# A tiny vision tower with routed experts: the loop over the steps of the expert stage written out

**Trace summary.** The page is one execution under the profiler, slowest core; times in us unless marked ns, Lnnn a source line. Parts: engine busy times, 40 slices in busy tenths (PEclk is TensorE's granted clock), DMA queues, the critical chain, the costliest instruction groups (busy, mean ns, idle before and its releaser), DMA issues. The chain is left out here.

```text
span 1102.0 us, 25586 instructions
## 1 busy us (share of the span) xinstructions
PE 1011.1 (92%) x7070; PEld 914.2 (83%) x7071; DVE 703.4 (64%) x1702; ACT 635.4 (58%) x2197; POOL 592.8 (54%) x630
## 2 busy tenths in 40 slices
PE   6999689999999999999997995789898898989987
PEld 5878579999999999999996971679797888978987
DVE  3555556666666666666664449667676666766666
ACT  2333447777777777777775433356574554656655
POOL 1444335555555555555554517647675566776656
PEclk9999989999999999999998885799999999999999
DMA  9776000000000000000002100233332233323332
GB/s 337 240 247 232 0 1 2 1 0 0 0 0 0 0 0 0 0 0 0 0 0 77 46 2 16 75 107 117 109 125 87 92 111 100 125 94 116 116 117 88
DMA packets 23152, 76.62 MB, mean 70 GB/s; under 512 B 2810, under 2 KB 5626, under 8 KB 22778
## 3 DMA queue, kind: packets, MB, share of 16 engines
q1 hardware_dynamic: 21016, 70.28, 18.9%
q10 hardware_dynamic: 2018, 5.13, 1.2%
HBM read 70.09 MB, written 5.31 MB: 68 GB/s over the span
## 5 line engine op out<-in xcount | busy, mean ns | idle before, releaser
L1175 POOL TENSOR_TENSOR hidden_lo<-hidden,hidden_hi 128x384 fp32r<-128x384 f32 x216 | 240.4, 1113 | 134.3 <-ACT hidden_hi L1287 132.3
L740 ACT ACTIVATE probs<-attn_ps,neg_max 128x144 f32<-128x144 f32 x576 | 209.1, 423 | 45.5 <-DVE neg_max L801 45.5
L1345 DVE TENSOR_TENSOR silu<-silu,gates 128x384 f32<-128x384 f32 x192 | 126.5, 659 | 99.3 <-ACT silu L1273 54.8
L1287 ACT ACTIVATE hidden_hi<-hidden 128x384 fp32r<-128x384 f32 x216 | 113.2, 524 | 79.7 <-DVE hidden L1316 70.2
L1273 ACT ACTIVATE silu<-g_ps 128x384 f32<-128x384 f32 x216 | 105.2, 487 | 86.2 <-PE g_ps L1215 84.2
L740 ACT ACTIVATION_READ_ACCUMULATOR probs<-attn_ps,neg_max 128x1 f32 x576 | 143.9, 250 | 0.0
L639 PE MATMUL attn_ps<-xn,y 128*128 (+1 forms) x1024 | 141.5, 287 | 0.0
L639 PEld LDWEIGHTS attn_ps<-xn,y 128*128 128x128 f32 x1024 | 135.0, 191 | 3.1
L584 POOL TENSOR_TENSOR probs<-probs,inv_sum 128x1152 f32<-128x1152 f32 x64 | 135.2, 2113 | 0.0
L1316 DVE TENSOR_TENSOR hidden<-silu,u_ps 128x384 f32<-128x384 f32 x216 | 119.6, 554 | 16.8 <-PE u_ps L1215 3.0
L582 POOL TENSOR_TENSOR rest<-probs,inv_sum 128x144 f32<-128x144 f32 x64 | 27.5, 430 | 182.0 <-DVE inv_sum L781 182.0
(11 more groups left out here) (175 smaller groups left out, 2430.7 us busy)
## 6 DMA issues: line engine op xcount, KB each, us to landing
gates<-gates_dram SPq DMA_DIRECT2D x96, 384.0 KB, 4.0
patches<-xp SPq DMA_DIRECT2D x32, 858.0 KB, 4.7
out<-resid ACTq DMA_DIRECT2D x6, 768.0 KB, 3.6
gu_raw<-egu_t SPq DMA_DIRECT2D x1, 2176.0 KB, 8.5
down_raw<-ed_t SPq DMA_DIRECT2D x1, 1088.0 KB, 10.7
gates_dram<-gate_t_sb SPq DMA_DIRECT2D x18, 32.0 KB
wt_sb<-w_tok SPq DMA_DIRECT2D x1, 384.0 KB, 3.9
posb<-pos SPq DMA_DIRECT2D x1, 72.0 KB, 4.4
```

Of the source, the lines that this page charges most:

```text
L740: a = act.activation(probs[:, par, m, t, :], ps[:, 3 * m + g, bass.ts(t % 3, L)], ACT.Exp, bias=neg_max[:, par, m, t:t + 1], accum_out=row ...
L1175: pool.tensor_tensor(hidden_lo[:, s, :], hidden[:, s % 2, :], hidden_hi[:, s, :].bitcast(F32), ALU.subtract).then_inc(hidden_split, 1)
L1287: act.activation(hidden_hi[:, s, :], hidden[:, s % 2, :], ACT.Identity).then_inc(hidden_high, 1)
L1345: dve.tensor_tensor(silu[:, s % 2, :], silu[:, s % 2, :], gates[:, bass.ds(b + s * XC, XC)], ALU.mult).then_inc(gates_free if last else ga ...
```

**Old kernel.**

| what | value |
|---|---|
| median of 3 runs | 1106.46 us (1106.17 to 1106.66) |
| the profiled execution, its own time | 1103.8 us |
| its span | 1102.0 us |
| granted TensorE clock, mean share of full speed | 0.957 |
| TensorE matmuls busy (PE) | 1011.1 us, 92% |
| VectorE busy (DVE) | 703.4 us, 64% |
| ScalarE busy (ACT) | 635.4 us, 58% |
| GpSimd busy (POOL) | 592.8 us, 54% |
| instructions in the profile | 25,586 |
| instruction fetches, queues q14 and q8 | 118 packets, 1.21 MB |

**Task.**

```python
def _swiglu(combined):
    gate, up = jnp.split(combined, 2, axis=-1)
    return jax.nn.silu(gate) * up
...
shared_out = _swiglu(xf @ shared_gate_up.T) @ shared_down.T
affinity = jax.nn.sigmoid(xf @ gate_w.T)
_, sel = jax.lax.top_k(affinity + expert_bias, TOP_K)      # TOP_K = 3 of 16
sel_aff = jnp.take_along_axis(affinity, sel, axis=1)
gating = sel_aff / (sel_aff.sum(axis=-1, keepdims=True) + 1e-09)
combined = jnp.einsum('td,efd->tef', xf, expert_gate_up)
hidden = _swiglu(combined)
expert_out = jnp.einsum('tef,edf->ted', hidden, expert_down)
sel_out = jnp.take_along_axis(expert_out, sel[:, :, None], axis=1)
out = shared_out + jnp.einsum('tk,tkd->td', gating, sel_out)
```

**Patch.** The loop over the steps becomes a loop of the program that writes the kernel, so all six steps are written out on all engines, and what depends on the step alone is a constant. The `If` around each expert stays, and so do the registers that count the units.

```diff
                 def load_used(i):
-                    eng.reg_mov(used, eng.value_load(active[0:1, bass.ds(i, 1)], min_val=0, max_val=2 ** E - 1))
+                    eng.reg_mov(used, eng.value_load(active[0:1, i:i + 1], min_val=0, max_val=2 ** E - 1))
...
-                load_used(0)
-                shared_unit(0)
-                for reg, grows, _ in counters:
-                    if grows:
-                        eng.reg_mov(reg, grows)
-                routed_units(0)
-
-                def later_step(i):
+                for i in range(XSTEPS):
                     load_used(i)
                     shared_unit(i)
                     for reg, grows, _ in counters:
-                        if grows:
+                        if i == 0 and grows:
+                            eng.reg_mov(reg, grows)
+                        elif grows:
                             eng.reg_add(reg, reg, grows)
                     routed_units(i)
 
-                with eng.Fori(1, XSTEPS - 1) as i:
-                    later_step(i)
-                later_step(XSTEPS - 1)
-
             def has_next(i):
 
-                return not isinstance(i, int) or i < XSTEPS - 1
+                return i < XSTEPS - 1
...
-                                     gates_dram[bass.ds(i, 1), e - 1, part].partition_broadcast(D)
+                                     gates_dram[i:i + 1, e - 1, part].partition_broadcast(D)
```

More of the change, by code:

```diff
@@ L1178, in shared_unit @@
                 def shared_unit(i):
-                    base = 0 if isinstance(i, int) and i == 0 else pool.snap(tiles)
+                    base = 0 if i == 0 else pool.snap(tiles)
                     for s in range(XN):
@@ L1231, in unit @@
                 def unit(i, e):
-                    first = isinstance(i, int) and i == 0 and e == 0
+                    first = i == 0 and e == 0
                     base = 0 if first else pe.snap(tiles)
@@ L1319, in shared_unit @@
                 def shared_unit(i):
-                    first = isinstance(i, int) and i == 0
+                    first = i == 0
                     base = 0 if first else dve.snap(tiles)
```

**Estimate beforehand.** TensorE was taken as the bound of the expert stage. Removing VectorE's jumps (10.8 us), between about 6 us and 16.2 us, was taken as 10.5 us, with constant addresses at nothing: 1096.0 us, range 1091 to 1101.

**After the run.** Faster: a run takes 1.6% less time than it did.

The changed kernel takes 1089.53 us (median of 4 runs, 1086.58 to 1089.99) against 1106.36 us before (4 runs): ratio 0.9842, 95% interval 0.9824 to 0.986, a gain of 16.8 us. The forecast was 10.5 us, and the range ended at 1091 us. The profiled execution took 1089.26 us, its span is 1087.3 us, 14.7 us shorter than before. All ratios are those of the means of the executions at the usual clock (two single ones in the experiments, at a mean granted clock of 0.736 and 0.555, don't count), so they are not exactly the quotients of the medians.

What follows compares the result with a forecast made beforehand.

Steps and rivals of the forecast that it cites:

- The jumps cost 10.8 us and lie on the path: Loop end after steps 1, 2 and 3: jumping back costs VectorE 10.8 us, and TensorE, the bound, can't make it up.
- The skips over unused experts stay, with their breaks: Expert stage, inside the steps: the breaks at skipped experts remain after the change, so no gain was counted there.
- The excess over the step without a jump, 16.2 us, is only an upper estimate: Steps 1 to 3 took 67.2, 70.3 and 67.7 us against 63.0 us without a jump; 16.2 us was the gain's upper estimate.
- Constant addresses are worth nothing: All steps: replacing register addresses gains nothing, as the step with register addresses, 63.0 us, was already the shortest.
- The way to the other side: code met for the first time is fetched late at each skip: Four written-out steps: one 3.85 us stall each, 15.4 us less the 10.5, would give 1111 us; slower had chance 0.05.

Runs made afterwards that it cites:

- the hint: Kernel before, loop kept, with one branch-prefetch instruction added at the top of each round on each engine: 1099.96 us against 1104.53 us, ratio 0.9954.

**Why the direction was right and the size too small.**

The main cause: VectorE's instruction stream no longer jumps back from the end of the loop body, where it stood 4.12, 3.48 and 2.76 us (10.36 us), each time with a packet of the instruction queue in the silence (2.36, 1.57 and 0.38 us). With the loop and its register addresses kept, and only the hint added, the three steps that end in a jump fell from 205.14 to 194.58 us, by 10.6 us, though the whole kernel gained only 0.46%, as later steps took part of it back. With all engines written out but VectorE, the kernel gained 0.38% of the 1.58%; with VectorE and ScalarE alone written out, 1.15%. ScalarE alone was not tried. The gain of 16.8 us is 6.3 us above the forecast because two more things went with the jumps: VectorE's stalls at a skip over unused experts in two steps, and stretches of TensorE at half its clock.

- **The jumps cost 10.8 us and lie on the path.** Right in the main: the stalls at the jumps were 10.36 us. That the hint won nearly the same number is partly luck. It also shortened the stalls inside these steps by 1.8 us, and with it TensorE kept the full clock; on the other side a stall of VectorE does not cost its whole length (2.08 and 1.93 us of stall made a step 1.7 and 1.3 us longer where only VectorE's code was moved). ScalarE stood about 2.5 us at each jump as well, but went on 1.2 to 2.5 us before VectorE did; TensorE's branch took 0.22 us.
- **The skips over unused experts stay, with their breaks.** This is the step that failed: the skips were a term of zero in the sum. The looped body held a fetch stall of 2.3 to 2.7 us on VectorE after four skipped experts in a row, in every step. Written out, VectorE's code lies elsewhere, and steps 1 and 2 lost theirs, 2.33 + 2.69 = 5.0 us of stall. At the rate of the moved code, 1.7 us for 2.08 and 1.3 us for 1.93, that is an estimate of 3.3 to 4.2 us. With VectorE's code moved by some 30 instructions the stalls appeared in steps 0, 1 and 2 instead of 3, 4 and 5; moved by some 60 they were gone.
- **TensorE's clock had no term in the sum either.** In steps 2 and 3, which had standstills of 1.79 to 2.43 us at the jumps and at the skips, TensorE ran at half its clock for 6.8 us each; after the change these two steps had the full clock throughout, and step 4 had 6.8 us at half. By estimate that is up to 6.8 us won and up to 3.4 us lost. How the 16.5 us of steps 1 to 3 divide among jumps, skips and clock is not shown more closely than this.
- **The excess over the step without a jump, 16.2 us, is only an upper estimate, since the steps use different experts.** The reason given is wrong: by the trace each step runs the same eight experts. The excess held the jumps and the clock of steps 2 and 3 together, and was nearer to the 16.5 us that these steps gained than the 10.5 us taken. That it was so near is luck, as the step of 63.0 us held a stall of 2.63 us itself: a step without any takes 61.6 us.
- **Constant addresses are worth nothing.** Supported. TensorE alone written out gave a ratio of 1.0007, though two new fetch stalls of its own blur that. The steps with the hint, with register addresses everywhere, took 64.8 to 65.0 us; less about 1.0 us of slower boundary (1.38 against 0.37 us) and the stall of 1.7 to 2.05 us, that is about 61.9 us, beside 61.6 us with constants.
- **The way to the other side: code met for the first time is fetched late at each skip.** It did happen, in two of four steps. TensorE had run its loop with no packet in q8 from 830 to 960 us. Written out, it stopped 2.56 and 2.69 us at a skip in steps 3 and 4. In step 3, at the full clock, this and VectorE's stall at the same skip made the step 2.0 us longer than step 2. Step 4, which had no jump to lose, grew from 62.99 to 66.18 us; most of that can be the clock, since TensorE's standstill took the place of one of 2.32 us behind VectorE, while 6.8 us at half the clock were new.

What the fetches look like by size: the page of the kernel after has q8, TensorE's queue, with 0.75 MB in 46 packets, 16.4 KB each, and q14 with 0.68 MB in 83, 8.2 KB each. From 32.2 to 205.2 us q8 moved 8 packets, and the trace has 2,017 instructions of TensorE there, 252 to a packet. By that estimate one takes 65 bytes, close to the 64 that the expectation for 60 instructions counts with, and a packet of q14 would hold about 126, if VectorE's instructions are as long.

Left open: why the fetch stalls of the same code differ in length from kernel to kernel (1.76 against 3.50 us on VectorE in step 3, once TensorE kept its loop; the packet began 1.71 us later there), whether a standstill of TensorE brings the lower clock, and which, and so why the parts of the change don't add up to the whole. A kernel with TensorE in its loop and VectorE's code placed free of stalls was not tried.

**What to carry to other kernels.**

Price a loop engine by engine: on each, look in the trace for the time between the branch that closes the loop and the next instruction. Where it is 2.5 to 4 us, as on ScalarE and VectorE here, writing the loop out took it away, and the hint left 0.4 to 0.8 us; where it is 0.2 us, as on TensorE, writing it out only added fetches (46 packets in q8 instead of 30, and a ratio of 1.0007). Look at TensorE's granted clock in the steps that are compared, as two steps of this kernel ran at 0.95 before and at 1.00 after. After any change of code length, look again at the skips over long bodies that don't run, as the same skip cost 0 or up to 3.5 us depending on the kernel around it.

**What the runs showed that was not expected.**

A wait named after a DMA can be a fetch of instructions. Two multiplies of VectorE, the one behind the skip in step 1 of the kernel before, and its like in the kernel with the hint:

```profile
790.80 0.56 DVE L1345 TENSOR_TENSOR silu<-silu,gates 128x384 f32<-128x384 f32 x1 [4.21 <-DMA gates<-gates_dram]
```

```profile
796.31 0.56 DVE L1345 TENSOR_TENSOR silu<-silu,gates 128x384 f32<-128x384 f32 x1 [4.26 <-issue]
```

They are the same stall: 2.33 of the 4.21 us is the stretch in which VectorE issued nothing. The gates that the first one needs were sent off from 779.45 us, and the trace has both halves landed by 784.1 us. A transfer for a later unit happened to land at 790.3 us, and got the name. Read as a wait for data, these rows looked untouched by the change, and the prediction passed them over.

A long branch also looks different by engine. On VectorE and ScalarE the branch itself stays short (63 and 50 ns) and the silence follows it, while TensorE's record of the branch holds the wait (2558 ns). That is no fixed mark: in step 0 of the kernel before, TensorE's silence of 2.94 us lies between a register move and its branch.
